# A post-LN decoder layer with routed experts: opening and tail written in another order, the skip row carried to the experts, first expert tile finished first

## The chip, the core and the metric

The kernel runs on one core of one Trainium2 chip. The metric is the device time of one execution in microseconds. Three runs of the kernel before took 1285.12, 1286.39 and 1288.4 us; the median is 1286.39.

## The reference, cut to what matters

64 sequences of 128 tokens with 128 channels pass three sublayers, each followed by a layer norm over the sum with its input:

```
x = LN(x + softmax(causal(x Wq (x Wk)^T / sqrt(128))) x Wv)          # one head
h = LN(x) * g_norm                                                   # 16 heads of 64, context 120 x 96
k, v = context Wkv, with a null key and value ahead: 121 keys a head
x = LN(x + LN(softmax(h Wq k^T / 8, masked) v Wout) * g_out)
logits = x Wg^T                                                      # 8 experts, top 2 of them
gates = softmax(top2);  position in the expert = running count over all 8192 tokens
dropped if position >= 2560
y_e = (gelu(x W1[:, :256]) * (x W1[:, 256:])) W2                     # fp32, 128 -> 2 x 256 -> 128
out = LN(x + sum over the token's two experts of gate * y_e)
```

The second `x`, the input of the experts, is called x2 in what follows. Each token has two result rows (j = 0 and 1), one for each of its experts.

## The kernel before, in words

The program is written engine by engine: a block for SyncE (DMA queue of loads and stores), one each for GpSimd (POOL), ScalarE (ACT), VectorE (DVE) and TensorE (PE). Nothing reorders the instructions: the order in a block is the order in the text, and semaphores (`s[...]`) join the engines.

**Opening and attention.** The 64 sequences go in 16 groups of four. `group(g)` has four steps k = 0 to 3, one for each sequence; on every engine `all_groups` calls it for 0, 1, a hardware loop, 15, and once more for 16. It is software-pipelined: inside group g the self-attention of group g+1 is done, the output product, norm and routing of group g-1 are finished. What group 0 needs is done before in the opening: the self-attention (`self_AV`, `self_S`, `self_PT`, `self_PV`), the turn of x1 (`turn_x1`) and `project`, 16 products of which parts 0 to 7 give K from the context and 8 to 15 give Q from x1 (each three matmuls of high and low halves, L1086 to L1088). ScalarE copies each part out of PSUM (`keep_kq`); `bank` says which of four PSUM banks a part has, so from part 4 on TensorE waits for an earlier copy (`a_kept`). L1163 and L1168 are the first scores, L1082 is any turn on TensorE. On POOL the memsets and selects of the constants end in `consts`, for which VectorE waits before the causal mask.

**Tail.** Call 16 of `group` holds only what is left of group 15: on TensorE the turn and weighting of the last probabilities (L1082, L1182), the output product L1246 (`Wout`) and `rank`, eight small matmuls for running counts (L1194); on POOL the rsqrt for the norms, the four steps of `scatter` (L538, two indirect DMAs each, 128 rows of x2 with a row number and gate, 130 floats, into `routed_rows` by slot) and a copy of x2 into the SBUF tile `routed` (L586); on VectorE the norms (L957 to L986), x2 (L951), `route_top2` (L897 to L905), `route_ranks` (L911) and `route_slots` (L919 to L933), which writes row number and gate into `routed` and the slots. `route_slots` waits for L586 (`rows_laid`), and L586 waits until the scatters of the group before have read `routed`. Eight scatters of group 15 end the tail. `x2` is also stored to its own DRAM tensor by SyncE. The zero rows of `result_rows` are written by SyncE in 16 DMAs during groups 0 and 1.

**Experts.** 40 tiles of 512 slots, five to an expert. SyncE loads a tile's rows (a ring of five). TensorE turns them (`turn_rows`), ScalarE and VectorE split them into halves (`rows_hi`, `rows_lo` L1011), `up` is the first product, ScalarE makes the gelu, VectorE multiplies with the gate half (`hid`, L1033), `down` is the second product, VectorE multiplies with the gate (`keep_y`, L1025), and POOL scatters the 512 rows into `result_rows` with four indirect DMAs (L603). `keep_y` writes one of two buffers, so that of tile t waits until the scatters of tile t-2 have landed. Within a tile TensorE's order is up(t), turn(t+1), down(t-1); VectorE's is hid(t), low rows (t+1), at each new expert the low weights (`w_lo`, L1017), keep_y(t-1).

**Tokens.** 16 groups of 512 tokens. SyncE loads x2 and the two result rows of each token, VectorE adds them (L1058, L1059) and takes mean and variance (L1062 to L1066), POOL makes the rsqrt and minus mean times rsqrt (four instructions, L502, L503, L620, L622), ScalarE applies both (L786), SyncE stores.

Names in the trace follow buffers and not use: the expert tiles lie where `kT` and `qT` were, so `kT<-ps_scores,qT` is `keep_y`, `kT<-qT,ps_work` is `hid`, and `P` and `qT` hold x2 and the result rows in the token stage.

## Time and profile before

| what | value |
|---|---|
| median of three runs | 1286.39 us |
| the profiled execution, and its span | 1285.93 us, 1284.2 us |
| busy over the span: PE, DVE, ACT, POOL | 1144.5 (89%), 910.9, 711.7, 747.7 us |
| opening, to the first scores | 0 to 41 us |
| attention loop | 41 to 953 us, PE busy 899.80, granted clock 1.00 |
| tail, to the first expert rows in SBUF | 953 to 1002 us |
| experts | 1002 to 1228 us |
| tokens | 1228 to 1284.2 us |

PE is TensorE's matrix engine, PEld its weight loads. The granted clock is that of TensorE as a share of the upper of its two levels (2.4 GHz; 0.5 is the lower, 1.2 GHz). The stages are cut where the trace shows the first instruction of the next. In the timelines below, a row is one run of like instructions: start in us, busy us, engine, line, operation, output and inputs with shapes, count, and in brackets the time that the engine stood idle before it and what released it (a semaphore's engine, a DMA, or "issue", where nothing that the profile shows was waited for). Rows of stretches have the stretch, its length, the busy us and the instructions (x) of PE, PEld, DVE, ACT and POOL, TensorE's granted clock, the busy share of the DMA engines and the GB/s that they moved. Rows of grouped instructions have the count, then busy us and mean ns of one, then the idle time before them and what ended most of it.

### The profile page before, as it was taken

How to read it: one execution, taken by the hardware profiler on the slowest of the kernel's cores; microseconds unless marked ns; L12 is line 12 of the kernel's file. 1: busy time of each engine (PE TensorE's matmuls, PEld its weight loads, DVE VectorE, ACT ScalarE, POOL GpSimd, SP SyncE). 2: the span in 40 equal slices, each digit the busy share in tenths (PEclk: the TensorE clock that was granted, in tenths of full speed). 3: DMA queues.
4: the chain of work that ended last, by engine and by line, in shares of the span. 5: the costliest groups of instructions: out<-in, count | busy, mean ns of one | idle time of the engine just before them, and what ended most of it. 6: DMA issues, size and time to landing. Idle time of an engine off the chain costs nothing. (4 is left out here: it accounts for less than half of the span.)

```text
span 1284.2 us, 28353 instructions
## 1 busy us (share of the span) xinstructions
PE 1144.5 (89%) x9795; PEld 975.7 (76%) x9795; DVE 910.9 (71%) x2016; ACT 711.7 (55%) x1124; POOL 747.7 (58%) x846
## 2 busy tenths in 40 slices
PE   5899999999999999999999999999982699999800
PEld 4788888888888888888888888888771588888700
DVE  3567787878788787878787787878773355554456
ACT  3666666666666666666666666666651233333225
POOL 4244464747464555647464665647555277777767
PEclk7999999999999999999999999999986799999955
DMA  7552310101010010101010100100001233233378
GB/s 228 224 186 76 146 39 11 43 16 35 14 32 25 22 33 14 38 13 42 13 35 16 30 27 20 37 12 18 9 22 36 63 95 100 82 101 87 108 234 259
DMA packets 70763, 84.78 MB, mean 66 GB/s; under 512 B 8922, under 2 KB 52963, under 8 KB 70720
## 3 DMA queue, kind: packets, MB, share of 16 engines
q1 hardware_dynamic: 61504, 67.28, 16.5%
q0 software_dynamic: 9216, 16.94, 4.1%
q8 instruction: 25, 0.41, 0.1%
q14 instruction: 18, 0.15, 0.0%
HBM read 39.84 MB, written 46.43 MB: 67 GB/s over the span
## 5 line engine op out<-in xcount | busy, mean ns | idle before, releaser
L532 POOL TENSOR_TENSOR P<-P,rec 128x968 f32<-128x968 f32 x128 | 231.1, 1805 | 179.4 <-DVE rec L889 178.2
L877 DVE TENSOR_REDUCE top<-ps_scores 128x8 f32<-128x968 f32 x128 | 147.8, 1155 | 83.1 <-PE ps_scores L1168 79.6
L603 POOL DMA_INDIRECT result_rows<-kT,qT x160 | 157.2, 983 | 71.3 <-issue 69.1
L680 ACT ACTIVATE P<-shifted,rn 128x968 f32<-128x968 f32 x128 | 140.8, 1100 | 89.5 <-DVE shifted L880 89.4
L538 POOL DMA_INDIRECT routed_rows<-routed,slot x128 | 132.2, 1032 | 96.6 <-DVE slot L931 57.8
L887 DVE TENSOR_REDUCE total<-P 128x8 f32<-128x968 f32 x128 | 148.0, 1156 | 29.1 <-ACT P L680 25.7
L880 DVE TENSOR_TENSOR shifted<-ps_scores,top 128x968 f32<-128x968 f32 x128 | 149.3, 1166 | 5.5
L1182 PE MATMUL ps_values<-PT,V 121*64 121x128 f32 x2048 | 144.3, 281 | 4.2 <-ACT PT L634 3.9
L1082 PE MATMUL ps_turned<-ident,P 128*121 128x128 f32 x1024 | 143.8, 283 | 2.9 <-POOL P L532 2.7
L634 ACT ACTIVATE PT<-ps_turned 121x1024 f32<-121x1024 f32 x128 | 130.3, 1018 | 19.6 <-PE ps_turned L1082 16.2
L1082 PEld LDWEIGHTS ps_turned<-ident,P 128*121 128x121 f32 x1024 | 121.6, 183 | 24.0 <-issue 18.5
L1168 PEld LDWEIGHTS ps_scores<-kT,qT 64*128 64x128 f32 x2048 | 135.5, 188 | 2.1
L1168 PE MATMUL ps_scores<-kT,qT 64*128 64x121 f32 x2048 | 134.2, 270 | 0.0
L1182 PEld LDWEIGHTS ps_values<-PT,V 121*64 121x64 f32 x2048 | 109.6, 137 | 28.1 <-issue 10.4
L1246 PEld LDWEIGHTS ps_work<-wout_sb,OT 128*128 128x128 f32 x1024 | 125.8, 194 | 6.7 <-ACT OT L634 0.9
L1246 PE MATMUL ps_work<-wout_sb,OT 128*128 128x128 f32 x1024 | 126.6, 277 | 0.7 <-ACT OT L634 0.7
L634 ACT ACTIVATE V<-ps_values 120x1024 f32<-120x1024 f32 x64 | 65.6, 1025 | 78.8 <-PE ps_values L1088 78.8
L1033 DVE TENSOR_TENSOR kT<-qT,ps_work 128x1024 f32<-128x1024 f32 x40 | 48.8, 1221 | 79.2 <-PE ps_work L1088 79.2
L634 ACT ACTIVATE OT<-ps_values 128x512 f32<-128x512 f32 x128 | 75.1, 587 | 49.9 <-PE ps_values L1182 49.8
L763 ACT ACTIVATE qT<-ps_values 128x1024 f32<-128x1024 f32 x40 | 41.1, 1028 | 97.2 <-PE ps_values L1088 97.2
L502 POOL TENSOR_SCALAR lne_o<-mv_o 128x1 f32<-128x1 f32 x64 | 15.0, 234 | 134.0 <-DVE mv_o L959 134.0
L1343 PE MATMUL ps_scores<-w_e,kT 128*128 128x128 f32 x640 | 77.8, 275 | 0.0
(194 smaller groups left out, 2359.5 us busy)
## 6 DMA issues: line engine op xcount, KB each, us to landing
routed_rows<-unused SPq DMA_DIRECT2D x20, 520.0 KB, 6.1
qT<-routed_rows SPq DMA_DIRECT2D x40, 260.0 KB, 2.7
result_rows<-zeros SPq DMA_DIRECT2D x16, 512.0 KB, 5.9
qT<-result_rows SPq DMA_DIRECT2D x16, 512.0 KB, 5.1
xT<-in_xT_dram SPq DMA_DIRECT2D x16, 256.0 KB, 2.6
x_raw<-in_x_dram SPq DMA_DIRECT2D x16, 256.0 KB, 2.8
tokens_x<-x SPq DMA_DIRECT2D x16, 256.0 KB, 2.3
P<-tokens_x SPq DMA_DIRECT2D x16, 256.0 KB, 4.2
```

Source lines behind the costliest of these rows:

```text
L532: pool.tensor_tensor(part, part, rec[half][:].unsqueeze(2).broadcast_to([T, HH, KEYS]), ALU.mult).then_inc(s["probs_normed"], 1)
L538: pool.indirect_dma_start(out=xs_d, out_offset=bass.IndirectOffsetOnAxis(ap=slot[:, j, b:b + 1], axis=0), in_=routed[:, j, b, :], in_offse ...
L603: pool.indirect_dma_start(out=ys_d, out_offset=bass.IndirectOffsetOnAxis(ap=xg[u % RING][:, r, D:D + 1].bitcast(I32), axis=0), in_=yg[u % ...
L634: return nc.scalar.activation(dst, src, ACT.Copy, **kw)
L680: nc.scalar.activation(P[k % 2][:, HH * half:HH * (half + 1), :].rearrange("p h j -> p (h j)"), shifted[half][:].rearrange("p b h j -> p ( ...
L877: chain.link(v.tensor_reduce(top[:], scores, AX_X, ALU.max))
L880: v.tensor_tensor(shifted[half][:], scores, top[:].unsqueeze(3).broadcast_to([T, 2, HB, KEYS]), ALU.subtract).then_inc(s["shifted_done"], 1)
L887: chain.link(v.tensor_reduce(total[half][:], part, AX_X, ALU.add))
L1082: return nc.tensor.transpose(dst, src, ident[:rows, :rows])
L1168: last = mm(ps_s[:, b, KEYS * i:KEYS * (i + 1)], qT[E * b:E * (b + 1), HB * half + i, k, :], kT[E * b:E * (b + 1), HB * half + i, k, :], s ...
L1182: last = mm(ps_v[E * (i % 2):E * (i % 2 + 1), half, T * (i // 2):T * (i // 2 + 1)], V[par][:, HH * half + i, :], PT[:, HB * (i % 2) + i // ...
L1246: last = mm(ps_w[:, W, 0:D], OT[:, j, :], wout_sb[:, j, :], start=(j == 0), stop=(j == 7))
```

## The change

Five edits, none of them inside the attention loop's own order.

1. **Opening.** TensorE takes K parts 0 to 2 ahead of the probability turn and part 3 behind it, 4 to 7 before x1 is turned, then Q parts 8 to 11, the first half of the first scores, and Q parts 12 to 15 after it. `first_bank` uses six banks of PSUM for it. ScalarE's copies follow, and its first exp stands ahead of the copy of the values. VectorE's causal mask waits for `causal_set` in place of all constants.
2. **Tail.** Call 16 of `group` is gone; what it did is written out by hand behind the loop on every engine. `rank` of the group before the last stands behind the second turn of the probabilities. The last group's rows have a buffer of their own (`routed_last`, `slot_last`), which ScalarE fills from x2 in two copies; POOL's eight scatters of the last group read it. ScalarE calls Gelu once at the end of the tail on a small tile.
3. **x2 through the results.** A routed row has 131 floats; the new one, 1 for j = 0 and 0 for j = 1, multiplies the row's x2 in `keep_y`, so that a token's first result row is gate * y + x2. x2 is stored straight into the first result rows, where it stays if that expert drops the token, and only the second result rows are zeroed. The tensor for x2, its loads and its addition in the token stage are gone. `result_rows` is laid out by token, then sequence, then j: from one partition (token) to the next are 128 rows, 64 KB.
4. **First expert tile.** `down` and `keep_y` of tile 0 run inside step 0, behind its turn and low rows; the step of tile 1 has none, and from step 2 on the order is that of before.
5. **Token stage.** Minus mean times rsqrt is one instruction on VectorE, of the group before; `final` has four buffers instead of two.

The diff, cut to its core:

```diff
-DW = D + 2
+DW = D + 3
-        x2_d = nc.dram_tensor("tokens_x2", [TOKENS, D], F32, kind="Internal").ap()
+        ys_by_token = ys_d.rearrange("(t b j) d -> t b j d", t=T, j=K2)
...
+        def first_bank(slot):
+            pair = (ps_t, ps_v, ps_t, ps_v, ps_t, ps_v, ps_w, ps_t)[slot // 2]
+            return pair[:, slot % 2, :]
...
-                sp.dma_start(rows2.rearrange("(b t) d -> t b d", t=T), x2[:]).then_inc(s["x2_saved"], 16)
+                sp.dma_start(ys_by_token[:, of, 0, :], x2[:]).then_inc(s["x2_saved"], 16)
-                part = ys_d[t * rows:(t + 1) * rows] if isinstance(t, int) else ys_d[bass.ds(t * rows, rows)]
-                return part.rearrange("(b t j) d -> t b j d", t=T, j=K2)
+                return ys_by_token[:, t * GB:(t + 1) * GB] if isinstance(t, int) else ys_by_token[:, bass.ds(t * GB, GB)]
...
+            norm_probs(2 * GB * NG, (B - 1) % 2, 1)
+            rsqrt(rs_o[:], mv_o[:, 1:2], lne_o[:]).then_inc(s["out_rstd"], 1)
+            scatter(0)
+            rsqrt(rs_o[:], mv_o[:, 1:2], lne_o[:]).then_inc(s["out_rstd"], 1)
+            rsqrt(rs2[:], mv2[:, :, 1], lne2[:]).then_inc(s["x2_rstd"], 1)
+            for b in range(1, GB):
+                scatter(b)
+            for b in range(GB):
+                scatter(b, routed_last)
...
+            copy(routed_last[:, 0, :, 0:D], x2[:])
+            copy(x2T[:].rearrange("p b t -> p (b t)"), ps_w[:, W, :]).then_inc(s["x2T_kept"], 1)
+            copy(logits[:].rearrange("p b e -> p (b e)"), ps_w[:, F, 0:GB * X]).then_inc(s["logits_kept"], 1)
+            copy(routed_last[:, 1, :, 0:D], x2[:]).then_inc(s["rows_laid"], 1)
+            keep_ex(NG)
+            nc.scalar.activation(lnt[:, 2, :], ex[:], ACT.Gelu).then_inc(s["act_chain"], 1)
...
-                v.tensor_tensor(yg[u % 2], ps_s[:, u % 2, :].rearrange("p (r d) -> p r d", r=4),
-                                xg[u % RING][:, :, D + 1:D + 2].broadcast_to([128, 4, D]), ALU.mult).then_inc(s["y_kept"], 1)
+                chain.link(v.tensor_tensor(yg[u % 2], ps_s[:, u % 2, :].rearrange("p (r d) -> p r d", r=4),
+                                           xg[u % RING][:, :, D + 1:D + 2].broadcast_to([128, 4, D]), ALU.mult))
+                for r in range(4):
+                    last = v.scalar_tensor_tensor(yg[u % 2][:, r, :], xg[u % RING][:, r, 0:D], xg[u % RING][:, r, D + 2:D + 3],
+                                                  yg[u % 2][:, r, :], ALU.mult, ALU.add)
+                last.then_inc(s["y_kept"], 1)
-                    if not isinstance(t, int) or t >= 1:
+                    if isinstance(t, int) and t == 0:
+                        keep_y(t, u)
+                    elif not isinstance(t, int) or t >= 2:
                         keep_y(t - 1, (u - 1) % (2 * GPX))
...
-                    chain.link(v.tensor_tensor(r3[u][:], x2b[u], yb[u][:, :, 0, :], ALU.add))
-                    v.tensor_tensor(r3[u][:], r3[u][:], yb[u][:, :, 1, :], ALU.add).then_inc(s["r3_summed"], 1)
+                    v.tensor_tensor(r3[u][:], yb[u][:, :, 0, :], yb[u][:, :, 1, :], ALU.add).then_inc(s["r3_summed"], 1)
+                v.scalar_tensor_tensor(nb3[u][:], mv3[u][:, :, 0], -1.0, rs3[u][:], ALU.mult, ALU.mult).then_inc(s["nb_set"], 1)
```

TensorE's opening before, from the scores of the self-attention (L1101) on; L1082 turns the probabilities sP, L1115 weighs with them, L1086 to L1088 are K parts:

```order
L1101 MATMUL ps_work<-xT,sA 128x128 x3
L1082 MATMUL ps_work<-ident,sP 128x128 [waits sP_done,sS_masked,ident_set]
L1082 MATMUL ps_work<-ident,sP 128x128 x3
L1115 MATMUL ps_work<-sV,sPT 128x128 [waits sV_kept,sPT_kept]
L1115 MATMUL ps_work<-sV,sPT 128x128 x3
L1151 MATMUL ps_scores<-ones_b,before 128x1 [waits consts]
L1086 MATMUL ps_turned<-ctxT_hi,wk_hi 128x480 [waits wk_split,ctxT_split]
L1087 MATMUL ps_turned<-ctxT_hi,wk_lo 128x480
L1088 MATMUL ps_turned<-ctxT_lo,wk_hi 128x480
L1086 MATMUL ps_turned<-ctxT_hi,wk_hi 128x480
L1087 MATMUL ps_turned<-ctxT_hi,wk_lo 128x480
L1088 MATMUL ps_turned<-ctxT_lo,wk_hi 128x480
```

And after (L1180 for L1101, L1161 for L1082, L1165 to L1167 for the parts):

```order
L1180 MATMUL ps_work<-xT,sA 128x128 x3
L1165 MATMUL ps_turned<-ctxT_hi,wk_hi 128x480 [waits wk_split,ctxT_split]
L1166 MATMUL ps_turned<-ctxT_hi,wk_lo 128x480
L1167 MATMUL ps_turned<-ctxT_lo,wk_hi 128x480
L1165 MATMUL ps_turned<-ctxT_hi,wk_hi 128x480
L1166 MATMUL ps_turned<-ctxT_hi,wk_lo 128x480
L1167 MATMUL ps_turned<-ctxT_lo,wk_hi 128x480
L1165 MATMUL ps_values<-ctxT_hi,wk_hi 128x480
L1166 MATMUL ps_values<-ctxT_hi,wk_lo 128x480
L1167 MATMUL ps_values<-ctxT_lo,wk_hi 128x480
L1161 MATMUL ps_work<-ident,sP 128x128 [waits sP_done,sS_masked,ident_set]
L1161 MATMUL ps_work<-ident,sP 128x128 x3
```

Three K parts stand ahead of the turn of sP, the third in a bank of ps_values, where the turn stood at once behind L1101.

TensorE's tail before, from `rank` of the group before the last (L1194) on; L1246 is the output product, L1182 weighs with the first probabilities of the last sequence:

```order
L1194 MATMUL ps_work<-picked,before 128x8 [waits logits_kept,picked_done]
L1194 MATMUL ps_work<-picked,ones_b 128x8
L1194 MATMUL ps_work<-picked,before 128x8
L1194 MATMUL ps_work<-picked,ones_b 128x8 x2
L1194 MATMUL ps_work<-picked,before 128x8
L1194 MATMUL ps_work<-picked,ones_b 128x8 x3
L1194 MATMUL ps_work<-picked,before 128x8
L1194 MATMUL ps_work<-picked,ones_b 128x8 x4
L1246 MATMUL ps_work<-wout_sb,OT 128x128 [waits out_centred,OT_kept]
L1246 MATMUL ps_work<-wout_sb,OT 128x128 x7
L1182 MATMUL ps_values<-PT,V 64x128 [waits PT_kept]
L1182 MATMUL ps_values<-PT,V 64x128 x7
```

And after, from the turn of those probabilities (L1161) on; L1277 is the output product, L1263 weighs, the second L1161 turns the second probabilities, L1294 is `rank`:

```order
L1161 MATMUL ps_turned<-ident,P 121x128 [waits PT_kept,probs_normed]
L1161 MATMUL ps_turned<-ident,P 121x128 x7
L1277 MATMUL ps_work<-wout_sb,OT 128x128 [waits out_centred,OT_kept]
L1277 MATMUL ps_work<-wout_sb,OT 128x128 x7
L1263 MATMUL ps_values<-PT,V 64x128 [waits PT_kept]
L1263 MATMUL ps_values<-PT,V 64x128 x7
L1161 MATMUL ps_turned<-ident,P 121x128 [waits probs_normed]
L1161 MATMUL ps_turned<-ident,P 121x128 x7
L1294 MATMUL ps_work<-picked,before 128x8 [waits logits_kept,picked_done]
L1294 MATMUL ps_work<-picked,ones_b 128x8
```

The output product no longer stands behind `rank`, which waits for VectorE's picks.

VectorE's first expert tiles before, from the first low weights (L1017) on; L1011 are low rows, L1033 `hid`, L1025 `keep_y`:

```order
L1017 TENSOR_TENSOR w_lo<-w_all,w_hi 128x512 [waits dve_chain,w1_hi_kept]
L1011 TENSOR_TENSOR xgT_lo<-ps_turned,xgT_hi 128x512 [waits xg_hi_kept]
L1033 TENSOR_TENSOR kT<-qT,ps_work 128x1024 [waits gelu_done,gates_done]
L1011 TENSOR_TENSOR xgT_lo<-ps_turned,xgT_hi 128x512 [waits xg_hi_kept]
L1033 TENSOR_TENSOR kT<-qT,ps_work 128x1024 [waits gelu_done,gates_done]
L1011 TENSOR_TENSOR xgT_lo<-ps_turned,xgT_hi 128x512 [waits xg_hi_kept]
L1017 TENSOR_TENSOR w_lo<-w_all,w_hi 128x512 [waits w1_hi_kept]
L1025 TENSOR_TENSOR kT<-ps_scores,qT 128x512 [waits y_done]
L1033 TENSOR_TENSOR kT<-qT,ps_work 128x1024 [waits gelu_done,gates_done]
```

After (L1082 low weights, L1076 low rows, L1102 `hid`, L1090 and L1093 `keep_y`):

```order
L1082 TENSOR_TENSOR w_lo<-w_all,w_hi 128x512 [waits dve_chain,w1_hi_kept]
L1076 TENSOR_TENSOR xgT_lo<-ps_turned,xgT_hi 128x512 [waits xg_hi_kept]
L1102 TENSOR_TENSOR kT<-qT,ps_work 128x1024 [waits gelu_done,gates_done]
L1076 TENSOR_TENSOR xgT_lo<-ps_turned,xgT_hi 128x512 [waits xg_hi_kept]
L1090 TENSOR_TENSOR kT<-ps_scores,qT 128x512 [waits y_done]
L1093 SCALAR_TENSOR_TENSOR kT<-qT,kT 128x128 [waits dve_chain]
L1093 SCALAR_TENSOR_TENSOR kT<-qT,kT 128x128 x3
L1102 TENSOR_TENSOR kT<-qT,ps_work 128x1024 [waits gelu_done,gates_done]
L1076 TENSOR_TENSOR xgT_lo<-ps_turned,xgT_hi 128x512 [waits xg_hi_kept]
L1082 TENSOR_TENSOR w_lo<-w_all,w_hi 128x512 [waits w1_hi_kept]
L1102 TENSOR_TENSOR kT<-qT,ps_work 128x1024 [waits gelu_done,gates_done]
```

`keep_y` of tile 0 stands ahead of `hid` of tile 1 instead of behind the low rows and weights that follow it, and is five instructions, the second of which waits for the first.

## Rows read from the trace of the kernel before

**Rows 1.** Busy time of the engines in four of the five stages.

```profile
0.00:41.00 41.00, 25.05 (x87) 19.17 (x89) 10.04 (x36) 16.45 (x32) 14.35 (x39) 0.75 0.77 267
...
953.00:1002.00 49.00, 14.11 (x115) 12.16 (x114) 16.04 (x74) 6.75 (x12) 24.01 (x27) 0.63 0.13 39
1002.00:1228.00 226.00, 205.56 (x1280) 177.88 (x1280) 105.99 (x127) 72.04 (x95) 157.23 (x160) 0.96 0.30 88
1228.00:1284.20 56.20, 0.00 (x0) 0.00 (x0) 40.84 (x160) 26.22 (x64) 37.66 (x64) 0.50 0.89 280
```

**Rows 2.** Timeline of TensorE, opening: start, busy us, line, operation, [idle before, releaser].

```profile
15.58 1.08 PE L1082 MATMUL ps_work<-ident,sP 128*128 128x128 f32 x4 [3.37 <-ACT sP L645]
...
27.62 0.74 PE L1086 MATMUL ps_work<-ctxT_hi,wk_hi 96*128 96x480 f32 x1 [1.50 <-DVE x1T_lo L842]
...
34.41 0.40 PE L1086 MATMUL ps_turned<-x1T_hi,wq_hi 128*128 128x512 f32 x1
...
40.96 0.38 PE L1163 MATMUL ps_scores<-mask_b,sel 64*128 64x484 bf16 x2 [0.89 <-ACT qT L634]
```

**Rows 3.** Busy time, one microsecond of the opening.

```profile
33.00:34.00 1.00, 1.00 (x5) 0.84 (x4) 0.00 (x0) 0.42 (x2) 0.00 (x0) 0.64 1.03 408
```

**Rows 4.** Timeline of the tail.

```profile
956.61 3.76 PE L1246 MATMUL ps_work<-wout_sb,OT 128*128 128x128 f32 x16
...
970.30 0.99 POOL L538 DMA_INDIRECT routed_rows<-routed,slot  x1 [3.14 <-issue]
...
985.13 0.17 DVE L919 TENSOR_SCALAR gate<-ex 128x4 f32<-128x4 f32 x1 [1.35 <-POOL routed L586]
```

**Rows 5.** Expert stage, groups of instructions: count, busy us, mean ns, idle before, releasers.

```profile
L603 POOL DMA_INDIRECT result_rows<-kT,qT x160 | 157.2, 983 | 71.3 <-issue 69.1 <-DVE kT L1025 2.1
...
L1033 DVE TENSOR_TENSOR kT<-qT,ps_work 128x1024 f32<-128x1024 f32 x40 | 48.8, 1221 | 79.2 <-PE ps_work L1088 79.2
```

**Rows 6.** Timeline of the first expert tiles.

```profile
1017.83 0.68 DVE L1025 TENSOR_TENSOR kT<-ps_scores,qT 128x512 f32<-128x512 f32 x1
...
1019.38 0.97 POOL L603 DMA_INDIRECT result_rows<-kT,qT  x1 [21.27 <-issue]
...
1022.43 0.69 DVE L1025 TENSOR_TENSOR kT<-ps_scores,qT 128x512 f32<-128x512 f32 x1 [0.40 <-PE ps_scores L1343]
```

**Rows 7.** Timeline where VectorE and POOL meet: attention loop, then expert stage.

```profile
139.72 1.80 POOL L532 TENSOR_TENSOR P<-P,rec 128x968 f32<-128x968 f32 x1 [1.45 <-DVE rec L889]
...
140.41 1.26 DVE L981 SCALAR_TENSOR_TENSOR r<-centred,rs_o,x_late 128x128 f32<-128x128 f32 x1
...
159.82 0.31 DVE L981 SCALAR_TENSOR_TENSOR r<-centred,rs_o,x_late 128x128 f32<-128x128 f32 x1
...
1042.12 0.69 DVE L1017 TENSOR_TENSOR w_lo<-w_all,w_hi 128x512 fp32r<-128x512 f32 x1 [0.19 <-ACT w_hi L634]
...
1042.40 1.26 POOL L603 DMA_INDIRECT result_rows<-kT,qT  x1 [0.30 <-issue]
...
1066.98 0.97 POOL L603 DMA_INDIRECT result_rows<-kT,qT  x1 [0.30 <-issue]
...
1067.62 0.69 DVE L1017 TENSOR_TENSOR w_lo<-w_all,w_hi 128x512 fp32r<-128x512 f32 x1 [0.31 <-ACT w_hi L634]
```

**Rows 8.** Timeline of the last scatters that VectorE waits for.

```profile
1215.41 0.97 POOL L603 DMA_INDIRECT result_rows<-kT,qT  x1 [0.30 <-issue]
...
1217.75 0.69 DVE L1025 TENSOR_TENSOR kT<-ps_scores,qT 128x512 f32<-128x512 f32 x1 [4.43 <-DMA result_rows<-kT,qT]
```

**Rows 9.** Timeline of VectorE in the token stage.

```profile
1231.57 0.69 DVE L1058 TENSOR_TENSOR r<-P,qT 128x512 f32<-128x512 f32 x1 [13.12 <-DMA qT<-result_rows]
1232.29 0.69 DVE L1059 TENSOR_TENSOR r<-r,qT 128x512 f32<-128x512 f32 x1
...
1276.26 0.38 DVE L1066 BATCH_NORM_AGGREGATE mv<-st 128x2 f32<-128x6 f32 x4 [0.16 <-DVE st L1062]
```

**Rows 10.** Busy time, the token stage's middle.

```profile
1232.00:1272.00 40.00, 0.00 (x0) 0.00 (x0) 36.19 (x142) 18.79 (x46) 31.62 (x53) 0.50 1.05 328
```

More of the change, by code:

```diff
@@ L284, in all_groups @@
             group(NG - 1)
-            group(NG)
         def alone(eng):
@@ L496, in _ @@
                 chain.link(pool.memset(rev[:, e:e + 1], float(X - e)))
+            for j in range(2):
+                chain.link(pool.memset(routed[:, j, :, D + 2], float(1 - j)))
             pool.memset(top[:], 0.0).then_inc(s["consts"], 1)
@@ L914, in route_slots @@
             def route_slots(g):
+                rows, places_to = (routed_last, slot_last) if isinstance(g, int) and g == NG else (routed, slot)
                 dve.wait_ge(s["ex_done"], g)
@@ new lines, in out_residual @@
+            def out_residual(g, k):
+                dve.wait_ge(s["out_rstd"], GB * g + (k - 1))
+                dve.wait_ge(s["out_centred"], GB * g + (k - 1))
+                if k == 3:
+                    dve.wait_ge(s["x1_saved"], g + 1)
+                res = x1[:, 0, :] if k == 2 else x1_of(g, k)
+                j = (k + 2) % GB
+                v.scalar_tensor_tensor(r2[:, j, :], centred[:], rs_o[:, 0:1], res, ALU.mult,
+                                       ALU.add).then_inc(s["r2_done"], 1)
+                dve.wait_ge(s["r2_done"], GB * g + (k - 1))
+                chain.link(v.bn_stats(st_o[:], r2[:, j, :]))
+                alone(dve)
+                last = v.bn_aggr(mv2[:, j, :], st_o[:])
+                if k == 1:
+                    last.then_inc(s["r2_var"], 1)
+                else:
+                    chain.link(last)
@@ L1185, in weigh, with gate_logits, combine, turn_x2 @@
                     last.then_inc(s["pv_done"], 1)
+            def gate_logits(g):
+                for b in range(GB):
+                    last = mm(ps_w[:, F, X * b:X * (b + 1)], x2T[:, b, :], wgT[:], start=True, stop=True)
+                last.then_inc(s["logits_done"], 1)
+            def combine():
+                for j in range(8):
+                    last = mm(ps_w[:, W, 0:D], OT[:, j, :], wout_sb[:, j, :], start=(j == 0), stop=(j == 7))
+                last.then_inc(s["wout_done"], 1)
+            def turn_x2(g):
+                pe.wait_ge(s["x2_done"], g)
+                for b in range(GB):
+                    last = turn(ps_w[:, W, T * b:T * (b + 1)], x2[:, b, :])
+                last.then_inc(s["x2T_done"], 1)
             def rank(g):
@@ L1244, in group @@
                         wait(pe, s["out_centred"], done - 2)
-                        for j in range(8):
-                            last = mm(ps_w[:, W, 0:D], OT[:, j, :], wout_sb[:, j, :], start=(j == 0), stop=(j == 7))
-                        last.then_inc(s["wout_done"], 1)
+                        combine()
                     if k == 1 and more(g):
```

261 lines of the change are left out of this document (155 added, 106 removed).

## Prediction

> **What bounds the kernel now.** I read the page's chain of waits first (its largest share is POOL's scatter of the results), then the busy time by stage, then the timeline of the places the diff touches. By stage the program has five parts. The attention loop (41 to 953 us) is TensorE's, which hardly rests in it. The other four are in [rows 1]. In the opening (0 to 41) TensorE is busy 25 of 41 us, at a mean granted clock of 0.75. In the tail (953 to 1002) nothing is busy for more than half of the 49 us: one long chain. In the expert stage (1002 to 1228) TensorE looks like the bound (206 of 226), but POOL is: its 160 indirect scatters take 0.98 us and 0.3 of issue before each [rows 5], so one every 1.28, four to a tile, 5.12 us a tile; TensorE's 206 us over 40 tiles, the first of them at the lower clock, come out just under that. In the token stage (1228 to 1284) VectorE is the busiest, beside DMA engines near full. The change leaves the loop alone and edits the other four, so I work out four terms and add them.
>
> **Opening.** Today TensorE stands still for 3.37 us before the probability turn at 15.58, and six of the eight K projections start only at 27.62, behind x1; the first Q follows at 34.41 and the first score matmul at 40.96 [rows 2]. The granted clock is at its lower level (1.2 GHz) from that idle stretch until it changes to the upper in 33 to 34 [rows 3]. After: K parts 0 to 2 fill the hole before 15.58, part 3 the next one, parts 4 to 7 run beside VectorE's layer norm, so Q is the first thing after x1 (about 27.1; the sP copy waits behind three K copies on ScalarE, about 0.4 us, which the faster clock of the value product repays). Only four Q parts stand before the first scores. Six K parts take 6.8 us from 27.62, nearly all at the half clock; a Q part has 512 columns where K has 480, so I give it 1.28: 27.1 + 5.1 + 0.8 of copy = 33.0 instead of 40.96. The other four Q parts (2.8 us at full clock) now stand between the first and the second half of the scores, and their copies delay the first exp by about 1 us, which leaves a gain of 6.5. If the clock stays full, 9; if x1 is as late as today and the half clock lasts, 4.
>
> **Tail.** Today the rank matmuls wait on VectorE, so TensorE sits idle and the output product runs at 3.76 us [rows 4]; moved behind the second turn, it starts about 1.4 us earlier. Worth: 0.7 to 3.8 us at x2, since the two scatters of the previous group still stand on POOL before the last rsqrt, one of them after a 3.14 us hole of "issue" [rows 4] that I can't promise to vanish. I take 2. Then VectorE waits 1.35 us for POOL's copy into `routed` [rows 4], which waits for the previous group's scatters; with its own buffer, filled by ScalarE in its idle time, that goes. The eight last scatters remain. Sum -3.3, bounds -0.7 to -5.2. The gelu table load was hidden already: 0.
>
> **Expert stage, first tile.** Today the order is up 0, up 1, down 0, up 2, down 1. After it is up 0, down 0, up 1, up 2, down 1. Down 0 fills a wait before up 1, and tile 0 is ready some 3 us sooner than at 1017.83 + 0.68 [rows 6]. But tile 1 is not: up 2 must now wait for hid 1 (1.22 us [rows 5]), which down 0 used to cover, so `keep_y` of tile 1 starts at about 1023.6 instead of 1022.43, and takes 1.2 us longer (next part): ready at 1025.5 instead of 1023.1. POOL finishes tile 0 at about 1021.6, idles, and starts tile 1 at 1025.8 instead of 1024.5 (1019.38 + 5.12). As POOL never catches up, the stage ends 1.3 us later. Bounds: -2.7 (all of tile 0's lead survives) to +3.
>
> **Expert stage, the x2 term.** `keep_y` gets four scalar_tensor_tensor of 128x128 whose two tensors both lie in SBUF, 0.31 us each [rows 7]: about 1.1 us a tile. VectorE has the time (1.22 for hid, 0.7 for the low rows, 1.9 for `keep_y`: 3.8 of 5.12). The question is POOL. The rows show a conflict: the same instruction takes 0.31 us alone and 1.26 when POOL's multiply has started before it; and the scatter at 1042.40 takes 1.26 instead of 0.97 because `w_lo`, VectorE's only instruction here with two SBUF inputs, runs until 1042.81 [rows 7]; the stage has four such long scatters, each under a `w_lo`. The delay of 0.29 counted back from 1042.81 is 1042.52: I read it so that a scatter reads SBUF once, about 0.12 us after its start, and waits if VectorE is inside such an instruction then. Today that is once in five tiles; after, every tile has a 1.1 us window against reads spaced 1.28 us. Once POOL is the bound, `keep_y` starts when the scatter two tiles back has landed, about 2.3 us after its last issue (1217.75 against 1215.41 for the last tile [rows 8]). Counted from there the window is 3.0 to 4.1 us after that issue, the reads come at 1.4, 2.7, 4.0: the third falls in the last of the four and waits about 0.15 us. 38 tiles of 0.15, plus a start-up in which single reads lose up to 0.8: +7 us. Bounds: 0 (reads slip between) and 43 (each tile loses 1.1).
>
> The Trainium skill (page "SBUF — State Buffer", section "Who interferes with whom") says that a VectorE instruction with two SBUF inputs contends with a GpSimd instruction that reads SBUF, and that whoever starts first keeps the port for its whole instruction. The rows on the multiply [rows 7] agree. For a scatter they don't go so far: `w_lo` at 1067.62 starts inside the scatter of 1066.98 and still takes 0.69 us [rows 7]. By the rule to the letter each of the four would wait for a scatter's end, which is the last rival below.
>
> **Token stage.** The x2 loads (a quarter of the bytes) and one of two adds go; two of four small POOL instructions become one on VectorE. VectorE's 16 groups run from 1231.57 to 1276.64, 2.82 us each; an add is 0.72 from start to start [rows 9]. 2.82 - 0.72 + 0.2 for the new small one = 2.30. DMA moves 328 GB/s at a busy share of 1.05 there [rows 10]; 0.79 MB a group at that rate is 2.40, and the 4 KB runs of the new layout should be cheaper than today's 1 KB. I take 2.35: 16 x 0.47 = -7.5, and about 1.1 off the 7.56 us between VectorE's last instruction and the end. -8.6; bounds -5 and -10.5. Halved zero fills run beside the loop: 0, as do the x2 stores, the same bytes in the same pieces.
>
> **Sum.** -6.5 - 3.3 + 1.3 + 7 - 8.6 = -10.1 from the profiled execution's 1285.93 (span 1284.2 and 1.73 around it; the median of the runs is 1286.39, so it stands for them): 1276.
>
> **Rivals.**
> - The four instructions cost POOL nothing (reads slip between them, or POOL gets the port between two): 1276 - 7 = 1269. For it: each lasts 0.31, less than `w_lo`. Against: the landing puts a read inside the window. 0.22.
> - The token stage stays with the DMA engines: the results now lie 64 KB apart from partition to partition, and no row of this kernel has such a transfer. At 2.8 us a group it keeps the old pace: 1276 + 7 = 1283. For it: the share of 1.05. 0.13.
> - The port holds POOL through all four instructions in every tile: one continuous hold of 1.1 us, 39 x 1.1 = 43 instead of 7, 1312. It makes the kernel slower from 0.45 us a tile on (17 us of other gains over 39 tiles). For it: the window covers most of the spacing, and single reads of today's stage would lose up to 1.0 in it. Against: a POOL that is late meets a later window. 0.10.
> - Scatters hold the port for their whole 0.97: four waits of some 1.0 a tile make VectorE's tile 7.8, 2.7 over POOL's: +100, about 1370. Against: `w_lo` at 1067.62. 0.02.
>
> **How the numbers follow.** The forecast has 0.53. Less than 0.3% (3.9 us) is what a measurement of this kernel can't tell from none. Faster: the first rival, nearly all of the forecast, a third of the second: 0.76. Same: the rest of the second and the edge of the forecast: 0.13. Slower: 0.11. The range leaves out the dear port cases at one end and, at the other, the two good ends coming together (opening 9, free port): 1264 to 1288.
>
> **What would show it.** First score matmul near 33 instead of 40.96, with the clock at half in between. Last `slots` 2 to 4 us sooner against the last norm. A POOL gap of about 4 us after the first four scatters, and tile 1 later than today against the first load. One scatter in each tile longer than 0.97 by 0.1 to 0.3, and a tile of about 5.3 instead of 5.12; if all are 0.97, the first rival; if one in each tile is near 2, the third. VectorE's token group near 2.3; at 2.8 with waits on loads, the second. I am wrong above all if the scatters' delay is several tenths more than 0.15 a tile.

## The result, and the profile after

The changed kernel takes 1266.56 us (median of four runs, 1264.06 to 1267.41), the kernel before 1287.39 beside it (1285.12 to 1289.82): a ratio of 0.9835, 95% interval 0.9811 to 0.9859. The profiled execution has a span of 1265.1 us instead of 1284.2, 19.1 less. Forecast were 10.1 less.

Busy time by stage of the changed kernel, the answer to [rows 1] (opening, tail, experts, tokens):

```profile
0.00:32.50 32.50, 21.07 (x73) 15.76 (x74) 10.01 (x36) 13.69 (x28) 15.49 (x41) 0.84 0.72 230
945.30:992.00 46.70, 13.22 (x116) 11.20 (x114) 18.36 (x74) 9.29 (x16) 23.24 (x28) 0.65 0.13 41
992.00:1221.00 229.00, 206.38 (x1280) 178.03 (x1280) 151.87 (x287) 70.78 (x94) 158.09 (x160) 0.96 0.27 83
1221.00:1265.10 44.10, 0.00 (x0) 0.00 (x0) 30.84 (x160) 26.35 (x64) 24.35 (x32) 0.50 0.84 286
```

The opening is 8.5 us shorter, the tail 2.3, the experts 3 longer, the tokens 12.1 shorter. Sharper is a list of events that both programs have, and by how much more the gap has moved at each:

| event | before | after | gap | this step | forecast |
|---|---|---|---|---|---|
| first scores of the loop | 40.96 | 32.50 | -8.46 | | |
| last scores of the loop | 949.79 | 942.14 | -7.65 | -7.65 | -6.5 |
| last routed scatter | 997.13 | 987.15 | -9.98 | -2.33 | -3.3 |
| first scatter of tile 1 | 1024.49 | 1016.29 | -8.20 | +1.78 | +1.3 |
| last scatter of results | 1225.63 | 1218.74 | -6.89 | +1.31 | +7 |
| end | 1284.2 | 1265.1 | -19.1 | -12.21 | -8.6 |

The timelines of after at these places, first TensorE's opening (compare [rows 2]):

```profile
15.52 0.63 PE L1161 MATMUL ps_work<-ident,sP 128*128 128x128 f32 x4 [1.41 <-ACT sP L655]
...
27.04 0.68 PE L1165 MATMUL ps_turned<-x1T_hi,wq_hi 128*128 128x512 f32 x1 [1.46 <-issue]
...
32.50 0.38 PE L1244 MATMUL ps_scores<-mask_b,sel 64*128 64x484 bf16 x2 [0.88 <-ACT qT L644]
```

The hole of 3.37 us is 1.41, and the first product after x1 is Q, at 27.04. The clock was still at the half afterwards, in single microseconds of the opening:

```profile
18.00:19.00 1.00, 1.00 (x7) 1.00 (x6) 0.00 (x0) 0.00 (x0) 0.00 (x0) 0.50 0.00 0
25.00:26.00 1.00, 0.59 (x4) 0.35 (x4) 0.00 (x0) 0.38 (x1) 1.00 (x2) 1.00 1.03 415
29.00:30.00 1.00, 1.00 (x4) 0.79 (x3) 0.00 (x0) 0.32 (x2) 0.39 (x1) 0.50 1.01 394
```

It rose to the upper level by 25 and fell once more, after TensorE had waited 1.46 for x1.

The tail (compare [rows 4]), POOL's first two scatters and its last, VectorE's x2 and gate:

```profile
957.46 1.10 POOL L532 DMA_INDIRECT routed_rows<-routed,slot  x1 [2.43 <-DVE slot L973]
961.72 0.98 POOL L532 DMA_INDIRECT routed_rows<-routed,slot  x1 [3.15 <-issue]
...
966.26 1.25 DVE L1013 TENSOR_SCALAR x<-r,mv,rs 128x128 f32<-128x128 f32 x4 [1.60 <-POOL rs L497]
...
975.34 0.17 DVE L961 TENSOR_SCALAR gate<-ex 128x4 f32<-128x4 f32 x1
...
987.15 0.97 POOL L532 DMA_INDIRECT routed_rows<-kT,slot_last  x1 [0.30 <-issue]
```

The wait of 1.35 for the copy is gone; the hole of 3.15 is still there, ahead of the norm that x2 needs.

The first expert tiles (compare [rows 6]), `keep_y` (L1090, L1093; of tile 1 its first row alone) and the first scatters of tiles 0 and 1, and the group of all result scatters (compare [rows 5]):

```profile
1003.58 0.69 DVE L1090 TENSOR_TENSOR kT<-ps_scores,qT 128x512 f32<-128x512 f32 x1 [1.54 <-PE ps_scores L1466]
1004.30 1.14 DVE L1093 SCALAR_TENSOR_TENSOR kT<-qT,kT 128x128 f32<-128x128 f32 x4
...
1006.41 0.97 POOL L616 DMA_INDIRECT result_rows<-kT,qT  x1 [18.29 <-DVE kT L1093]
...
1013.55 0.69 DVE L1090 TENSOR_TENSOR kT<-ps_scores,qT 128x512 f32<-128x512 f32 x1 [0.40 <-PE ps_scores L1466]
...
1016.29 0.97 POOL L616 DMA_INDIRECT result_rows<-kT,qT  x1 [5.08 <-DVE kT L1093]
```

```profile
L616 POOL DMA_INDIRECT result_rows<-kT,qT x160 | 158.1, 988 | 73.5 <-issue 48.9
```

Tile 0 has a lead of 5.08 us, and POOL waits it away. A scatter takes 988 ns in the mean, 5 more than before.

VectorE in the token stage (compare [rows 9]), one whole group from 1226.76 on, the last, and a stretch of the stage (compare [rows 10]):

```profile
1224.71 0.69 DVE L1135 TENSOR_TENSOR r<-qT 128x512 f32<-128x512 f32 x1 [11.98 <-DMA qT<-result_rows]
1225.43 0.87 DVE L1138 BATCH_NORM_STATS2 st<-r 128x6 f32<-128x128 f32 x4
1226.46 0.38 DVE L1142 BATCH_NORM_AGGREGATE mv<-st 128x2 f32<-128x6 f32 x4 [0.15 <-DVE st L1138]
1226.76 0.66 DVE L1135 TENSOR_TENSOR r<-qT 128x512 f32<-128x512 f32 x1
1227.45 0.87 DVE L1138 BATCH_NORM_STATS2 st<-r 128x6 f32<-128x128 f32 x4
1228.47 0.38 DVE L1142 BATCH_NORM_AGGREGATE mv<-st 128x2 f32<-128x6 f32 x4 [0.15 <-DVE st L1138]
1228.77 0.13 DVE L1127 SCALAR_TENSOR_TENSOR nb<-mv,rs 128x4 f32<-128x4 f32 x1
1228.82 0.68 DVE L1135 TENSOR_TENSOR x<-qT 128x512 f32<-128x512 f32 x1
...
1258.45 0.38 DVE L1142 BATCH_NORM_AGGREGATE mv<-st 128x2 f32<-128x6 f32 x4
```

```profile
1225.00:1257.00 32.00, 0.00 (x0) 0.00 (x0) 28.70 (x150) 21.58 (x53) 21.58 (x28) 0.50 0.97 331
```

A group takes (1258.83 - 1224.71) / 16 = 2.13 us. The new small instruction costs 0.05 from its start to the next one's, and only the first group waits for a load.

### The profile page after: what moved, and what is told of

The parts are those of the page before. It is cut to its first block, busy times and chain, and to the rows that moved or that the text cites. A ratio compares the mean times of both kernels' runs of the same rounds, so it can differ in the third digit from the quotient of the medians.

```text
span 1265.1 us, 28403 instructions
## 1 busy us (share of the span) xinstructions
PE 1143.2 (90%) x9795; PEld 973.7 (77%) x9795; DVE 948.8 (75%) x2176; ACT 712.7 (56%) x1127; POOL 735.5 (58%) x817
## 4 chain that ended last, share of the span: by engine, by line
PE 63%; DVE 13%; issue 11%; POOL 7%; ACT 2%; DMA 2%; POOLq 0%; DVEq 0%; SPq 0%; ACTq 0%
PE ps_work L1277 8%; PE ps_turned L1161 8%; PE ps_values L1263 7%; PE ps_scores L1249 6%; POOL result_rows L616 6%; PE ps_values L1165 3%; PE ps_work L1165 3%; PE ps_values L1166 2%; PE ps_values L1167 2%; PE ps_turned L1165 2%; PE ps_work L1166 2%; PE ps_work L1167 2%; PE ps_scores L1244 2%; PE ps_turned L1166 2%; PE ps_turned L1167 2%
## 5 line engine op out<-in xcount | busy, mean ns | idle before, releaser
L532 POOL DMA_INDIRECT routed_rows<-routed,slot x120 | 124.3, 1036 | 89.6 <-DVE slot L973 56.2
L1263 PE MATMUL ps_values<-PT,V 121*64 121x128 f32 x2048 | 144.3, 281 | 3.8 <-ACT PT L644 3.5
L1161 PE MATMUL ps_turned<-ident,P 128*121 128x128 f32 x1024 | 143.8, 283 | 2.0 <-POOL P L526 1.8
L1161 PEld LDWEIGHTS ps_turned<-ident,P 128*121 128x121 f32 x1024 | 121.6, 183 | 23.1 <-issue 18.5
L1277 PEld LDWEIGHTS ps_work<-wout_sb,OT 128*128 128x128 f32 x1024 | 124.7, 192 | 8.8 <-ACT OT L644 3.0
L1263 PEld LDWEIGHTS ps_values<-PT,V 121*64 121x64 f32 x2048 | 109.6, 137 | 27.6 <-issue 10.4
L1277 PE MATMUL ps_work<-wout_sb,OT 128*128 128x128 f32 x1024 | 125.5, 276 | 2.6 <-ACT OT L644 2.6
L1102 DVE TENSOR_TENSOR kT<-qT,ps_work 128x1024 f32<-128x1024 f32 x40 | 48.8, 1221 | 35.9 <-PE ps_work L1167 35.9
```

The lines of the kernel that those rows point to most:

```text
L532: pool.indirect_dma_start(out=xs_d, out_offset=bass.IndirectOffsetOnAxis(ap=(slot if rows is routed else slot_last)[:, j, b:b + 1], axis=0 ...
L1161: return nc.tensor.transpose(dst, src, ident[:rows, :rows])
L1263: last = mm(ps_v[E * (i % 2):E * (i % 2 + 1), half, T * (i // 2):T * (i // 2 + 1)], V[par][:, HH * half + i, :], PT[:, HB * (i % 2) + i // ...
L1277: last = mm(ps_w[:, W, 0:D], OT[:, j, :], wout_sb[:, j, :], start=(j == 0), stop=(j == 7))
```

## The experiments

**e1: the order of the first two tiles.**

```diff
-                    if isinstance(t, int) and t == 0:
-                        down(t, u)
-                    elif not isinstance(t, int) or t >= 2:
+                    if not isinstance(t, int) or t >= 1:
                         down(t - 1, (u - 1) % (2 * GPX))
```

and the same for `keep_y`.

> The changed kernel with the first two expert tiles in the order of before (up 0, up 1, down 0, up 2, down 1) on TensorE and VectorE. Theory (the early tile 0 is bought with a wait that all later tiles pay): POOL's first scatters start about 3 us later than 1006.41, but those of tile 1 follow without a gap, near 1014.5 instead of 1016.29, and the program ends 1.8 us sooner. Rival (tile 0's lead is worth something because POOL is the bound from its first scatter): the program ends 3 us later. Second rival: no difference within 0.5 us, because the stage ends with TensorE's last tile and not with POOL.

Measured 1265.67 us, ratio to before 0.9837 (0.9820 to 0.9853), as the changed kernel. Its last routed scatter, the first scatters of tiles 0 and 1, and the first row of tile 1's `keep_y`:

```profile
987.88 0.97 POOL L532 DMA_INDIRECT routed_rows<-kT,slot_last  x1 [0.30 <-issue]
...
1011.39 0.97 POOL L616 DMA_INDIRECT result_rows<-kT,qT  x1 [22.54 <-DVE kT L1093]
...
1013.15 0.69 DVE L1090 TENSOR_TENSOR kT<-ps_scores,qT 128x512 f32<-128x512 f32 x1 [0.40 <-PE ps_scores L1464]
...
1016.50 0.97 POOL L616 DMA_INDIRECT result_rows<-kT,qT  x1 [0.31 <-issue]
```

Tile 1 starts 28.62 us after the last routed scatter. In the changed kernel it is 29.14, in the other runs with the same code here (e2, e10, e7, e3) 28.83, 28.51, 28.38 and 28.24. These five stand in the order in which TensorE's granted clock rose to its upper level during the first expert product: 12.8, 12.0, 11.3, 11.0 and 10.9 us after the last routed scatter. In e1 it rose 13.0 after it and in the trace of before 12.8, so e1 is best compared with the changed kernel and with before.

`keep_y` of tile 1 starts 25.27 us after the last routed scatter in e1 and 25.30 before, but 26.40 in the changed kernel: the new order makes it 1.1 later. In e1 that gains only 0.5, because there the four scatters of tile 0 (from 23.51 on) end so late that POOL comes to tile 1 at 28.62. The other 1.26 of this step of +1.8 belong to `keep_y`'s four new instructions: with the order of before, tile 0 is scattered at 23.51 with them and at 22.25 without them. This rests on one trace each. Of the three expectations the first has the mechanism (tile 1 follows without a gap) but not the size, 0.5 against 1.8; in the run's time, 0.9 below the changed kernel's with overlapping ranges, it can't be seen.

**e2: the opening of before** on TensorE and ScalarE (`project` and `keep_kq` with `bank`, two K parts ahead of x1, the other six and all Q behind it, all ahead of the scores).

> The changed kernel with the order and the banks of the opening of before on TensorE and ScalarE (the causal mask still waits for its own semaphore). Theory: the first scores stand at about 41 instead of 32.5, and the last of the loop 7.6 us later (942.14 to 949.8), so that the time is 7.6 us longer, about 1274. Rival: the loop takes up part of a late start, the last scores are 3 us later or less, and the 7.65 us between the two traces came from elsewhere.

Measured 1273.10 us, ratio 0.9892 (0.9875 to 0.9908): 6.5 more than the changed kernel by the medians, 7.3 by the two ratios to the kernel before, and 7.2 by the spans of the two traces. First and last scores of the loop in its trace:

```profile
41.08 0.38 PE L1238 MATMUL ps_scores<-mask_b,sel 64*128 64x484 bf16 x2 [0.89 <-ACT qT L644]
...
949.92 0.38 PE L1238 MATMUL ps_scores<-mask_b,sel 64*128 64x484 bf16 x2
```

They stand where they stood before (40.96 and 949.79). The loop takes up nothing of the late start; the theory holds.

**e3: result rows by sequence, as before** (runs of 1 KB to load; VectorE's row numbers change with it).

```diff
-        ys_by_token = ys_d.rearrange("(t b j) d -> t b j d", t=T, j=K2)
+        ys_by_token = ys_d.rearrange("(b t j) d -> t b j d", t=T, j=K2)
...
```

> The changed kernel with the result rows laid out as before (sequence, token, j: runs of 1 KB for a load, 512 bytes for x2 and zeros), all else as changed. Theory A (the length of the runs lets the DMA engines keep up): a group of 0.79 MB at the 328 GB/s of before takes 2.40 us instead of 2.13, VectorE waits for loads, and the program is 4 us longer, 1270 to 1271. Theory B (VectorE alone sets the pace, whatever the layout): within 1 us of 1266.6.

Measured 1265.80 us, ratio 0.9839 (0.9823 to 0.9856): theory B. The same stretch of its token stage:

```profile
1224.00:1256.00 32.00, 0.00 (x0) 0.00 (x0) 28.71 (x150) 21.69 (x53) 21.64 (x29) 0.50 1.03 331
```

The engines of the DMA are busier for the same bytes (1.03 against 0.97), VectorE's 28.71 us are the same. In this trace, in that of the changed kernel and in that of before VectorE waits for the first load and for no other, so the share of 1.05 that I had read as the limit ([rows 10]) was none.

**e6: `keep_y` without the four instructions.**

> The changed kernel without the four scalar_tensor_tensor of each tile; it leaves x2 out of the result of every token whose first expert kept it. Theory (the four instructions delay POOL's reads a little, once a tile): every scatter not under the low weights takes 0.97, the 38 tiles from 1016.29 on are 2 to 3 us shorter, and tile 1 starts about 1.1 sooner: 3 to 4 us off. Rival (they cost POOL nothing, the long scatters have another cause): the long scatters stay, 1.1 us off at most. Second rival (the price is hidden in gaps): same time within 0.5 us.

Measured 1263.32 us, ratio 0.9821 (0.9805 to 0.9837): 3.2 off by the medians, as the theory has it, but 1.8 by the ratios to the kernel before. Only four scatters take longer than 1.0, all under the low weights; before there were four, and a fifth of 1.00:

```profile
L616 POOL DMA_INDIRECT result_rows<-kT,qT x160 | 156.9, 981 | 71.1 <-issue 46.9
```

From tile 1 on the stage takes 201.06 us (before 201.14, after 202.45), and tile 1 starts 2.2 sooner than after, 1.3 sooner than in e3, whose clock rose nearly as early (10.9 against 10.6 us after the last routed scatter). With the same code as after, the stage from tile 1 on takes 201.13 in e3, 201.57 in e10 and 202.10 in e2. So the first tiles' later start is the surer part of the price of the four; the port's part is between nothing and 1.4 us, by what else is late in a trace.

**e4: the same four with one tensor in PSUM.**

```diff
-  v.scalar_tensor_tensor(yg[u % 2][:, r, :], xg[u % RING][:, r, 0:D], xg[u % RING][:, r, D + 2:D + 3],
-                         yg[u % 2][:, r, :], ALU.mult, ALU.add)
+  v.scalar_tensor_tensor(yg[u % 2][:, r, :], ps_s[:, u % 2, D * r:D * (r + 1)], xg[u % RING][:, r, D + 1:D + 2],
+                         xg[u % RING][:, r, 0:D], ALU.mult, ALU.add)
```

> The changed kernel with the four instructions of each tile reading the product in PSUM and x2 in SBUF (gate times product plus x2) in place of two SBUF tensors; the same number of instructions at the same place. It leaves out the factor that keeps x2 out of a token's second result row. Theory (VectorE holds a port against POOL only while an instruction with two SBUF tensors runs): no scatter takes more than 1.0 except those under the low weights, 3 to 5 of 160 in place of 22, and from tile 1's first scatter to the last it is 201.1 to 201.5 us in place of 202.45. Rival (the long scatters come from DMA traffic or from VectorE's mere being busy): 16 or more long scatters stay.

Three scatters are long, all under the low weights: the port is shown. But the stage did not become shorter (203.29 from tile 1 on), which I had expected. POOL's gaps grew instead, 2.19 us at tile 31 and 1.21 at tile 35. TensorE's wait ahead of the first, then `keep_y` and the scatter, and the granted clock behind TensorE's wait:

```profile
1166.38 1.12 PE L1161 MATMUL ps_turned<-ident,qT 128*128 128x128 f32 x4 [3.01 <-DMA qT<-routed_rows]
...
1170.37 0.69 DVE L1090 TENSOR_TENSOR kT<-ps_scores,qT 128x512 f32<-128x512 f32 x1 [1.52 <-PE ps_scores L1466]
1171.10 1.13 DVE L1093 SCALAR_TENSOR_TENSOR kT<-ps_scores,qT 128x128 f32<-128x128 f32 x4
...
1173.10 0.97 POOL L616 DMA_INDIRECT result_rows<-kT,qT  x1 [2.19 <-DVE kT L1093]
```

```profile
1166.50:1169.50 3.00, 3.00 (x15) 3.00 (x16) 0.69 (x1) 0.60 (x1) 2.39 (x3) 0.50 0.47 132
```

POOL waits for `keep_y`, which is 1.14 us longer than before and waits for TensorE. TensorE had waited 3.01 us for rows and then worked at the lower clock for some 3 us. The same fall of the clock, behind a wait of 2.40 to 3.01 us for rows, stands in five traces (e1, e4, e6, e7, e9), and these five alone have a gap of more than the usual 0.30 us ahead of tile 31 (0.59 to 2.19). So e4's long stage has a cause of its own and does not speak against the port: e11 below, which has long scatters under the low weights alone and no fall, takes 200.71. Ahead of the wait stands a hole of 1.79 to 1.81 us between two scatters of tile 28, in all thirteen traces; what makes it stays open, as does the gap at tile 35. One run, 1267.08 us.

**e5: one addition of 512 columns** (`yg + xg`, both in SBUF) for the four.

> The changed kernel with one addition of 512 columns (two SBUF tensors, about 0.69 us) in place of the four of 128 columns; it leaves out the factor that keeps x2 out of the second result row. Theory (the port is held through one whole instruction, and set free between two): fewer but longer delays, single scatters of up to 1.45, as under the low weights, and a sum of delays of 3 us or more in place of 2.36 over the stage. Rival (the hold is a matter of columns, set free within an instruction too): no delay over 0.15 outside the low weights.

Fourteen scatters are long, three of them under the low weights, single ones of the others up to 1.49; the delays sum to 3.4 us over the stage. One run, 1266.29 us. One of the eleven, VectorE's addition and the scatter:

```profile
1053.45 0.69 DVE L1092 TENSOR_TENSOR kT<-qT,kT 128x512 f32<-128x512 f32 x1
```

```profile
1053.51 1.49 POOL L616 DMA_INDIRECT result_rows<-kT,qT  x1 [0.30 <-issue]
```

In all eleven the scatter's start and its delay add up to 0.56 to 0.58 behind the addition's start, and in the three to the same behind the start of the low weights, an instruction of 0.69 too. The hold lasts as long as the instruction; the theory holds.

**e7: POOL's norms ahead of the eight scatters in the tail.**

```diff
-            scatter(0)
             pool.wait_ge(s["out_var"], B)
...
-            for b in range(1, GB):
+            for b in range(GB):
                 scatter(b)
```

> The changed kernel with POOL's three norms of the tail ahead of all eight scatters of the group before the last, instead of two scatters ahead of the second norm. Theory (the hole of 3.15 us stands between the first two scatters and moves with them): x2 starts 20.5 us after the last scores of the loop instead of 24.1, and the last group's eight scatters start 33.3 us after them instead of 35.9. Rival (the hole strikes at a point of time or at the first new instructions behind the loop, whatever they are): it then stands ahead of a norm, and x2 comes no sooner than 23.5.

Last scores at 941.05. POOL's first two scatters, VectorE's x2 and POOL's last scatter:

```profile
962.04 1.11 POOL L532 DMA_INDIRECT routed_rows<-routed,slot  x1 [0.18 <-issue]
966.35 0.99 POOL L532 DMA_INDIRECT routed_rows<-routed,slot  x1 [3.19 <-issue]
...
984.23 0.97 POOL L532 DMA_INDIRECT routed_rows<-kT,slot_last  x1 [0.30 <-issue]
```

x2 (961.90) comes 20.85 us after the last scores instead of 24.12, and the hole went with the scatters. From the second on they stand without a gap; the last starts 43.18 after the last scores instead of 45.01, 1.8 sooner (1.7 for the first of the last eight, 2.6 expected: POOL is now late, not the slots). Of the 1.8 us only 0.6 reach the end of this trace: from tile 1 on its expert stage takes 204.35 us instead of 202.45, with the fall of the clock and the gap ahead of tile 31 that are told of under e4. One run, 1265.23 us.

**e10: the last group's rows laid by POOL in the common buffer.**

> The changed kernel with the last group's rows laid by POOL into the common buffer behind its scatters, as before. Theory: VectorE waits for that copy again, about 1 us, and the last eight scatters start 1.0 to 1.4 us later after the last scores than 35.9. Rival (the slots, not the rows, are last): no difference within 0.3 us.

VectorE waits again:

```profile
976.35 0.17 DVE L963 TENSOR_SCALAR gate<-ex 128x4 f32<-128x4 f32 x1 [1.47 <-POOL routed L604]
```

and the last eight scatters start 37.58 us after the last scores instead of 35.92: 1.66, a little over the 1.0 to 1.4 expected. The theory holds. One run, 1266.78 us.

**e8: 50 matmuls on TensorE while it waits for the first rows.**

> The changed kernel with 50 matmuls of 128x512 into a bank that nobody reads, on TensorE between the last slots and the first expert rows, where it stood idle for 17.4 us. Theory (the first expert product runs at the lower clock because TensorE was idle before it): the granted clock is 1.0 over up 0, its twelve matmuls end 4.3 us or less after the low rows are ready in place of 5.4, and tile 1's first scatter comes 2 us sooner after the last routed scatter than 29.1. Rival (the clock falls again in the 1.5 us between the turn and the product): no change.

The clock around the first expert product (995.2 to 999.7):

```profile
985.00:992.00 7.00, 6.33 (x28) 4.89 (x27) 0.00 (x0) 0.00 (x0) 2.90 (x3) 1.00 0.22 67
992.00:994.00 2.00, 0.66 (x4) 0.42 (x4) 0.00 (x0) 0.29 (x1) 0.00 (x0) 1.00 0.97 310
994.00:996.00 2.00, 0.82 (x2) 0.74 (x3) 0.69 (x1) 0.30 (x1) 0.00 (x0) 0.82 0.70 262
996.00:998.00 2.00, 2.00 (x6) 1.56 (x5) 0.00 (x0) 0.00 (x0) 0.00 (x0) 0.50 0.00 0
998.00:1000.00 2.00, 2.00 (x10) 1.54 (x9) 0.21 (x1) 1.02 (x1) 0.00 (x0) 0.83 0.00 0
```

It fell in spite of them, behind two waits of 1.68 and 1.50, and rose before the product's end (in the changed kernel at its end). Tile 1 comes 28.09 after the last routed scatter; the five runs without the matmuls have 28.24 to 29.14, 28.62 in the mean. But e3, without the matmuls, has 28.24, and its clock rose 10.9 us after the last routed scatter as it did here. So what they are worth, 0.15 to 0.5, is not told from the spread, and not the 2 expected: the rival is nearer than the theory. One run, 1265.69 us.

**e9: x2 in both result rows.** The sum is then twice what is wanted if the gates are doubled too, and the norm with four times its constant makes the same of it. The flag, the product ahead and the zero rows go. The edit's core, `keep_y`:

```diff
...
+  v.scalar_tensor_tensor(yg[u % 2][:, r, :], ps_s[:, u % 2, D * r:D * (r + 1)], xg[u % RING][:, r, D + 1:D + 2],
+                         xg[u % RING][:, r, 0:D], ALU.mult, ALU.add)
```

> The changed kernel with x2 in both result rows of a token and doubled gates, so that the sum is twice the one wanted and the norm (with four times the small constant) makes the same of it. keep_y is then four instructions alone, gate times product in PSUM plus x2 in SBUF, without the multiplication ahead and without two SBUF tensors; no zero rows are written, x2 is stored twice. Theory (the price of the four instructions in the changed kernel is that a tile is ready 1.14 us later, not the port): tile 0 and 1 are scattered 0.7 us sooner after the last routed scatter than in the changed kernel (19.3 and 29.1), no scatter is long outside the low weights, and the program takes 1264 to 1266. Rival (the stage is bound by TensorE): the same time as the changed kernel within 0.5 us.

Measured 1264.76 us, ratio 0.9824 (0.9807 to 0.9842), within the theory's 1264 to 1266, and no long scatter outside the low weights. Tiles 0 and 1 come 18.46 and 28.42 after the last routed scatter, 0.8 and 0.7 sooner than in the trace of after, but not sooner than in e3 (18.42 and 28.24), whose clock rose sooner (10.9 us after the last routed scatter, 12.5 here). So this fits the 0.7 of the theory, but in the run's time alone it is not told from noise.

**e11: e7, e8, e9 and the order of e1 together.**

> The changed kernel with POOL's norms ahead of the scatters in the tail (1.7 us), the matmuls that keep TensorE's clock up before the experts (2 us), the first two tiles in the order of before (0.5) and x2 in both result rows (0.7 and what the port costs). Theory: these add, since each stands on the chain from the last scores to POOL's first scatters: 1261 to 1263. Rival (TensorE and the ring of loads set the end of the expert stage): POOL waits more often between tiles, and it is 1264 or more.

Measured 1261.26 us (1260.09 to 1262.05), ratio to before 0.9798 (0.9783 to 0.9812); the changed kernel's runs are 1264.06 to 1267.41, so the two don't overlap. The output product in the tail, the last routed scatter, the first of tile 0 and of tile 1:

```profile
955.70 3.46 PE L1265 MATMUL ps_work<-wout_sb,OT 128*128 128x128 f32 x16 [0.70 <-ACT OT L638]
...
985.97 0.97 POOL L530 DMA_INDIRECT routed_rows<-kT,slot_last  x1 [0.30 <-issue]
...
1007.36 0.97 POOL L610 DMA_INDIRECT result_rows<-kT,qT  x1 [20.42 <-issue]
...
1012.48 0.97 POOL L610 DMA_INDIRECT result_rows<-kT,qT  x1 [0.30 <-issue]
```

26.51 us to tile 1 instead of 29.14, then 200.71 to the last scatter. Tile 1 follows tile 0 without a gap, where e9, with the order of the change, has one of 5.15. The time is the one expected, but its parts are not: the last routed scatter comes 44.54 us after the last scores instead of 45.01, 0.5 sooner and not the 1.7 that were summed, since the output product took 3.46 us, with a granted clock of 0.50 over 956.5 to 959.5 (in e7 2.05 us), and x2 came 22.20 after the last scores (in e7 20.85). The loop, whose last scores came 0.7 sooner, and the expert stage from tile 1 on, 200.71 instead of 202.45, made up for it; in that the sum is luck. These edits were not taken apart further.

## Why the prediction was right in direction and half the size

- **Opening**: right. Expected were 33.0 for the first scores and 6.5 in the end, found 32.50 and 7.65. K and Q parts stood where they were put, and the clock was at its lower level for most of Q, as assumed. By e2 nearly all of it reaches the end: 7.2 of the 7.65, by the spans of the two traces.
- **Tail**: right in both its parts. VectorE's wait went (1.35; e10: 1.66), and x2 gained 0.95 against the last scores, near the lower bound, because the hole between the first two scatters stayed on the chain (e7).
- **First tile**: right in the mechanism, +1.78 for +1.3. Tile 1's `keep_y` starts 1.1 later by the order (1.2 expected) and is 1.17 longer (1.2 expected), and tile 1's scatters no longer follow tile 0's, as e1 and before show beside the changed kernel. The missing 0.5 is the time from `keep_y`'s end to the scatter: I put it at 0.3, and it is 0.87, which [rows 6] has for tile 0 (1017.83 + 0.68 to 1019.38).
- **Port**: the mechanism was right and the term mis-sized, +7 against +1.3; as e3, e10 and e2 have 201.13, 201.57 and 202.10 for the same stretch, and before 201.14, the term is between 0 and 1.3. The failing step is the delay of 0.15 in every tile and up to 0.8 in the start-up. In the four traces with this `keep_y` (after, e1, e2, e3) scatters that start 0.35 us behind the first of the four take 1.11, falling one for one to 0.97 at 0.50; again 1.12 at 0.60 to 0.97 at 0.76, and 1.13 at 0.86 to 0.97 at 1.01. POOL gets its turn between two of the instructions: no delay exceeds 0.16, starts at 0.24 to 0.33 or 0.51 to 0.53 have none, and only 19 of 160 scatters of the changed kernel are hit, for 1.95 us in all. The low weights hit three, for 0.45, where before they hit four, for 1.45. The third rival (a hold through all four) is refuted by that. The first rival (nothing, 1269) was nearer than the forecast, and its reason, that POOL gets the port between two, is most of what is seen. The second tensor in PSUM takes the delays away (e4), one long instruction makes them long (e5). The Trainium skill (page "SBUF — State Buffer", sections "Who interferes with whom" and "SBUF: two separate sides") has it that a VectorE instruction with two SBUF inputs contends with a GpSimd instruction that reads SBUF, and that one with at most one SBUF input, outside its two-port modes, does not; e4 (no long scatter outside the low weights) and e5 (eleven) bear that out. That whichever starts first has the shared ports for its whole instruction holds here of VectorE's instruction, not of a whole scatter of 0.97.
- **Token stage**: -12.2 for -8.6, two steps failed. The new small instruction was put at 0.2 and takes 0.05, which makes 2.82 - 0.72 + 0.05 = 2.15, found 2.13. And I took 2.35 because all of a group's 0.79 MB had to pass in the group's time at 328 GB/s. But four of the sixteen loads are issued before VectorE's first group, and the last stores end behind its last: over its 44.1 us the stage moves no more than 286 GB/s, and VectorE waits for no load but the first. Layout has no part in it (e3). 16 x 0.69 = 11.0 and 1.3 less behind VectorE's last aggregate make the 12.2.

The two mis-sized terms are 5.7 and 3.6 us, together 9.3; the other three differ from theirs by 0.3 the other way.

## What to carry to other kernels

A DMA share near 1 in a stretch is no proof of a bound: look for an engine that waits for a load; where none does, cost the stage by the busiest engine, and count the loads that a ring has made ahead. A contention is worth its hold once for each time it is met, so cost it by the longest single instruction and the chance of meeting it, not by the whole burst. In a stage where two engines are nearly even, look at the granted clock of every trace before two of them are compared: here five traces with a fall of some 3 us have gaps of up to 2.19 us that the others lack, e4 among them, which had taken a delay away, and with one rise that came up to 1.9 us later tile 1 came up to 0.9 later.
